# The last tile of a conditioned FFN worked by halves, with the turn of the tile before it moved ahead on TensorE

## The chip, the cores and the metric

One core of one Trainium2 chip runs the kernel. The metric is the device time of one execution in microseconds (us); of several runs the median is taken. The engines are named as in the profile: PE (TensorE matmuls), PEld (TensorE's loads of the stationary operand), DVE (VectorE), ACT (ScalarE), POOL (GpSimd), SP (the queue that issues every DMA here).

## The reference

`x` holds 128 batches of 32 tokens of width 256. A conditioning layer makes `h` from each batch, a quantized gated FFN follows, and `x` is added again.

```python
q_emb = relu(q @ W3 + b3)
z = (n * v + sum(v, axis=1)) * q_emb[:, None, :]
h = relu(z @ W2c + b2)
xq = quant(h)                             # rounded to 127 steps of the row's maximum
x1, x3 = split(xq @ w13.T, 2)             # 2 x 704 columns
gated = square(relu(x1)) * x3
inner = gated * rsqrt(mean(gated * gated) + eps) * norm_w
out = x + quant(inner) @ w2.T             # 704 -> 256
```

So each token's row of 704 gated values is squared and averaged, and searched for its largest normed value, before one of them can be rounded for the last product.

## The kernel before, in words

4096 tokens are 32 tiles of 128 tokens. Each engine runs its own hand-written program over "steps", one for each tile: steps 0 to 3 are written out, then comes a loop of four steps a round, then the steps to 34 are written out again (`run`, L264). In a step the engines work on several tiles at once: `COND_AHEAD`, `TURN_AHEAD`, `TURN_BEHIND` and `DOWN_BEHIND` say by how many tiles a piece of work runs ahead of or behind the step's own tile. Semaphores (`x1_ready`, `g_ready` and so on) count finished tiles, and `done(engine, sem, tile)` (L236) waits for the count. The order on an engine is the order in which the program is written; nothing reorders it.

One tile t passes these stages, each named by its tile in memory:

- PE, `up` (L442): 16 products of 352 columns in four groups of four. Groups 1 and 2 fill the two banks of `ps_x1`, groups 3 and 4 those of `ps_x3`. `x1_ready` and `x3_ready` are given when both banks are full.
- ACT (L555, L558): `r` = relu of `ps_x1` times a scale, `rr` = its square, 704 columns each.
- DVE, `gate` (L592): `g` = `ps_x3` times the scale times `rr`, 704 columns.
- ACT (L574): the sum of squares of `g` into `ss`, and the squares themselves into `gg`.
- DVE, `gate_floor` and `gate_peak` (L600, L608): a lower bound from `ss`, then the largest value of `gg` times the squared norm weights, into `squares`.
- POOL (L380, L390): `ss` plus eps, then `powers` = (peak, mean square) to the power -0.5.
- DVE, `gate_round` (L637): `gq` = `g` times power times norm weight, rounded to int8, in three pieces: 512 columns, 128 columns, and 64 columns doubled to 128 bytes. It runs in the step after.
- PE, `turn_gated` (L451): three transposes of pairs of int8 columns, into `ps_turn_g`.
- ACT, `leave_turn` (L544): copies the turned tile into `iqT`, 768 columns.
- PE, `down` (L460): 11 products of 256 columns over six blocks of `iqT`. DVE's `residual` (L652) adds `x` and makes `y`, and SP stores it (L308, L320).

In step s of the steady state PE does `up(s)`, the conditioning products and the turn of hidden tiles further on, `turn_gated(s-2)` and `down(s-3)`. `turn_gated(t)` waits for `gq` of tile t and for `iqT` of tile t-1, as `ps_turn_g` is one buffer, which ACT must have copied out. ACT does `r`, `rr`, hidden-tile work, the squares of `g`, and then `leave_turn(s-2)` as the last work of a step.

The end is written with exceptions already. In step 31 (`TILES - 1`) ACT copies tile 29 out after `rr` and before the squares (L567), and DVE makes `residual(28)` after the peak (L711). In step 33 PE does `down(30)` first and `turn_gated(31)` after it (L497, L501).

Of the kernel before, what the change touches and what calls it, by code (L numbers as in the profile page):

```python
# [37 lines left out]
P = 128  # L38
F32 = mybir.dt.float32
F32R = mybir.dt.float32r  # L40
F16 = mybir.dt.float16
I8 = mybir.dt.int8
# [4 lines left out]
QMAX = 127.0  # L47
# [16 lines left out]
def adaln_ffn_kernel(nc, x, x_turned, head, w_cond, b2, w13, w2, norm_w, out):  # L64
# [18 lines left out]
    with ExitStack() as ctx:  # L83
# [58 lines left out]
        floor = sb("floor", [P, 2])  # L142

        squares = sb("squares", [P, 2, 2])
        powers = sb("powers", [P, 2, 2])
# [9 lines left out]
        ps_out = psum("ps_out", [P, BANK])  # L155
        turn_h = ps_turn_h[:, 0:P]
        turn_g = ps_turn_g[:, 0:TURNS * P]

# [54 lines left out]
        y_ready = sem("y_ready")  # L213


        LAST = TILES - 1 + DOWN_BEHIND
# [41 lines left out]
        def product_bank(t):  # L258
            return ps_x1[:, 0, :] if t.first_is(TILES - 3) else ps_h[:, :] if t.first_is(TILES - 2) else ps_out[:, :]

        def slot(t):
# [63 lines left out]
        def _(pool):  # L325
# [44 lines left out]
            def step(s):  # L370
# [31 lines left out]
        def _(pe):  # L402
# [48 lines left out]
            def turn_gated(t):  # L451
# [6 lines left out]
                last.then_inc(turn_g_ready, 1)  # L458

            def down(t):  # L460
                if t.first_is(0):
                    pe.wait_ge(w2_rounded, CHUNKS)
                    pe.wait_ge(w2_split, WHOLE + 1)
                    pe.wait_ge(qemb_ready, 2)
                done(pe, iqT_ready, t)
                if t.ahead(3).live:
                    done(pe, y_ready, t.ahead(-1))
                elif t.first_is(TILES - 1):
                    done(pe, y_ready, t.ahead(-3))
                else:  # L470
                    done(pe, r_ready, Tile(0, TILES - 1))
                ps = product_bank(t)
                parts = [(k, w) for k in range(WHOLE) for w in (w2_hi, w2_lo)] + [(WHOLE, w2_hi)]
                for n, (k, w) in enumerate(parts):
                    last = pe.matmul(ps[:, 0:D], iqT[:, t.j, k, :], w[:, k, :], start=(n == 0), stop=(n == len(parts) - 1))  # L475
                last.then_inc(out_ready, 1)

            def step(s):
                cond = s.ahead(COND_AHEAD)
                if s.live:  # L480
                    for part, ps, emptied, ready in ((0, ps_x1, r_ready, x1_ready), (1, ps_x3, g_ready, x3_ready)):
                        done(pe, xqT_ready, s)
                        done(pe, emptied, s.ahead(-1))
                        up(s, part, 0, ps)
                        if s.first_is(0) and part == 1:
# [25 lines left out]
        def _(act):  # L511
# [32 lines left out]
            def leave_turn(t):  # L544
                done(act, turn_g_ready, t)
                act.activation(iqT[:, t.j, :, :].rearrange("p (k b) n -> p k b n", b=2),  # L546
                               turn_g.bitcast(I8).rearrange("p (k n b) -> p k b n", k=TURNS, b=2), ACT.Copy).then_inc(iqT_ready, 1)

            def step(s):
                t = s  # L550
                if t.live:
# [13 lines left out]
                if s.first_is(1):  # L565
                    round_down(WHOLE, CHUNKS)
                if s.first_is(TILES - 1):  # L567
                    leave_turn(s.ahead(-TURN_BEHIND))
                t = s
                if t.live:  # L570
# [3 lines left out]
                    act.activation(gg[:, t.j, :], g[:, t.j, :], ACT.Square, scale=H ** -0.5, accum_out=ss[:, t.j:t.j + 1]).then_inc(ss_ready, 1)  # L574
                if s.ahead(-TURN_BEHIND).live and not s.first_is(TILES - 1):
                    leave_turn(s.ahead(-TURN_BEHIND))
# [11 lines left out]
        def _(dve):  # L588
# [19 lines left out]
            def gate_peak(t):  # L608

                dve.tensor_tensor_reduce(out=gg[:, t.j, :], in0=gg[:, t.j, :], in1=normw_squared[:], scale=float(H) / QMAX ** 2,  # L610
                                         scalar=floor[:, t.j:t.j + 1], op0=ALU.mult, op1=ALU.max, accum_out=squares[:, t.j, 0:1]).then_inc(peak_ready, 1)

            def hidden_waits(t):
# [23 lines left out]
            def gate_round(t):  # L637
# [6 lines left out]
                for out, cols in ((gq[:, t.j, 0:PAIRED], slice(0, PAIRED)), (last_pairs[:, 0, :], slice(PAIRED, PAIRED + P))):  # L644
                    dve.scalar_tensor_tensor(out=out, in0=g[:, t.j, cols], scalar=powers[:, t.j, 0:1], in1=normw_rows[:, cols],  # L645
                                             op0=ALU.mult, op1=ALU.mult)
                cols = slice(PAIRED + P, H)
# [39 lines left out]

            def live_step(s):
                t = s.ahead(COND_AHEAD)
                gate(s)  # L690
# [12 lines left out]
                done(dve, floor_ready, s)  # L703
                if s.ahead(-DOWN_BEHIND).live and not s.first_is(TILES - 1):
                    residual(s.ahead(-DOWN_BEHIND))
# [3 lines left out]
                if s.first_is(1):  # L709
                    split_down_rest()  # L710
                if s.first_is(TILES - 1):  # L711
                    residual(s.ahead(-DOWN_BEHIND))

# [67 lines left out]
```

## Time and profile before

| what | value |
|---|---|
| time, median of 3 runs | 191.1 us (190.83 to 191.55) |
| time of the profiled execution | 190.88 us |
| its span, first to last instruction and transfer | 189.1 us |
| busy in the span: PE, DVE, ACT, POOL | 177.6, 163.2, 132.5, 102.5 us |

The profiled execution's time holds 1.8 us beside its span. All times below are us from the span's start, and of that execution. A row of the timeline is one instruction, or several alike in a row (x3). Matmuls are pipelined, so the start of one to the start of the next is what it costs, while its own duration also holds the way through the array. ACT and DVE start an instruction up to 0.1 us before the end of the one ahead, where it does not need its result.

### The profile page before, as it was taken

The numbers are of one execution on the slowest core, as the hardware profiler recorded it, in microseconds if no ns is written. First come the engines' busy times: TensorE is split into PE (matmuls) and PEld (weight loads), VectorE is DVE, ScalarE is ACT, GpSimd is POOL, SyncE is SP. The second block draws the span as 40 slices with busy tenths as digits, with TensorE's granted clock in tenths as the row PEclk, the third lists the DMA queues.
The fourth block names the chain that finished last, engine by engine and source line by source line (L and its number), as shares of the span: only waits on it lengthen the run. The fifth ranks groups of instructions, "written<-read, shape, count | busy, mean of one in ns | idle before, by whom it ended". The sixth has DMA issues, their size and how long they took to land.

```text
span 189.1 us, 4219 instructions
## 1 busy us (share of the span) xinstructions
PE 177.6 (94%) x1142; PEld 159.1 (84%) x1142; DVE 163.2 (86%) x426; ACT 132.5 (70%) x235; POOL 102.5 (54%) x234
## 2 busy tenths in 40 slices
PE   7997966899999999999999999999999999999873
PEld 3665855899989989999889989999889999999762
DVE  2275699998999899998999999999999999998881
ACT  2485864787778877776777887776777788887930
POOL 1168787655455566655455466664555555644230
PEclk9999999999999999999999999999999999999999
DMA  5954201121222222222211122222222111123212
GB/s 160 348 163 180 71 12 46 33 85 56 90 63 70 57 83 83 83 83 83 80 59 59 56 80 83 83 83 83 83 82 65 52 58 50 56 65 111 84 31 83
DMA packets 14845, 15.77 MB, mean 83 GB/s; under 512 B 1649, under 2 KB 13810, under 8 KB 14834
## 3 DMA queue, kind: packets, MB, share of 16 engines
q1 hardware_dynamic: 14834, 15.64, 26.7%
q8 instruction: 5, 0.08, 0.2%
q14 instruction: 6, 0.05, 0.1%
HBM read 11.44 MB, written 4.19 MB: 83 GB/s over the span
## 4 chain that ended last, share of the span: by engine, by line
PE 73%; POOL 7%; DVE 6%; issue 4%; ACT 4%; DVEq 0%; POOLq 0%
PE ps_x L448 35%; PE ps_out L475 20%; PE ps_h L432 14%; PE ps_turn_g L457 2%; DVE g L596 2%; POOL zT L362 2%; POOL zT L354 1%; ACT rr L558 1%; ACT r L555 1%; ACT iqT L546 1%; DVE gq L645 1%; POOL w_lo L337 1%; DVE gg L610 1%; POOL powers L390 1%; PE ps_turn_h L440 1%
## 5 line engine op out<-in xcount | busy, mean ns | idle before, releaser
L448 PE MATMUL ps_x<-w_hi,xqT 128*128 128x352 f32 x256 | 83.8, 328 | 2.3 <-DVE g L596 1.7
L448 PE MATMUL ps_x<-w_lo,xqT 128*128 128x352 f32 x256 | 82.4, 323 | 0.0
L390 POOL TENSOR_TENSOR powers<-squares,minus_half 128x2 f32<-128x2 f32 x32 | 22.6, 705 | 55.3 <-DVE squares L610 55.3
L448 PEld LDWEIGHTS ps_x<-w_hi,xqT 128*128 128x128 f32 x256 | 48.1, 188 | 4.0 <-issue 2.2
L574 ACT ACTIVATE gg<-g 128x704 f32<-128x704 f32 x32 | 25.4, 794 | 33.5 <-DVE g L596 33.5
L448 PEld LDWEIGHTS ps_x<-w_lo,xqT 128*128 128x128 f32 x256 | 48.1, 188 | 0.1
L475 PE MATMUL ps_out<-w_hi,iqT 128*128 128x256 f32 x180 | 46.7, 295 | 0.9 <-ACT iqT L546 0.9
L432 PE MATMUL ps_h<-w2c_sb,zT 128*128 128x256 f32 x128 | 36.0, 405 | 2.7 <-POOL zT L362 2.6
L475 PE MATMUL ps_out<-w_lo,iqT 128*128 128x256 f32 x150 | 37.1, 281 | 0.0
L475 PEld LDWEIGHTS ps_out<-w_hi,iqT 128*128 128x128 f32 x180 | 33.9, 188 | 1.3 <-ACT iqT L546 1.1
L645 DVE SCALAR_TENSOR_TENSOR gq<-g,powers,normw_rows 128x512 int8<-128x512 f32 x64 | 33.7, 565 | 0.9 <-POOL powers L390 0.5
L596 DVE SCALAR_TENSOR_TENSOR g<-ps_x,inv,rr 128x704 f32<-128x704 f32 x32 | 30.3, 947 | 2.1 <-ACT rr L558 1.5
L610 DVE CUSTOM_DVE_ANT_0 gg<-gg,normw_squared,floor 128x704 f32<-128x704 f32 x32 | 31.7, 989 | 0.1
L432 PEld LDWEIGHTS ps_h<-w2c_sb,zT 128*128 128x128 f32 x128 | 22.4, 193 | 9.3 <-POOL zT L362 6.9
L475 PEld LDWEIGHTS ps_out<-w_lo,iqT 128*128 128x128 f32 x150 | 28.3, 189 | 0.0
L555 ACT ACTIVATE r<-ps_x,inv 128x704 f32<-128x704 f32 x32 | 27.0, 842 | 1.4 <-PE ps_x L448 1.4
L546 ACT ACTIVATE iqT<-ps_turn_g 128x768 fp32r<-128x768 int8 x32 | 25.4, 794 | 3.2 <-PE ps_turn_g L457 3.2
L354 POOL TENSOR_TENSOR zT<-xT,qemb_n 128x256 f32<-128x256 f32 x31 | 22.4, 723 | 7.7 <-ACT qemb_n L530 7.2
L558 ACT ACTIVATE rr<-r 128x704 f32<-128x704 f32 x32 | 25.3, 791 | 1.0
L362 POOL TENSOR_TENSOR zT<-zT,total_q 128x256 f32<-128x256 f32 x31 | 19.6, 631 | 4.5
L649 DVE SCALAR_TENSOR_TENSOR gq<-g,powers,normw_rows 128x128 int8<-128x128 f32 x32 | 20.9, 654 | 0.0
L661 DVE SCALAR_TENSOR_TENSOR y<-ps_out,inv,x_res 128x256 f32<-128x256 f32 x30 | 14.5, 484 | 7.4 <-DVE floor L606 4.8
(61 smaller groups left out, 185.2 us busy)
## 6 DMA issues: line engine op xcount, KB each, us to landing
x_res<-x SPq DMA_DIRECT2D x32, 128.0 KB, 2.1
out<-y SPq DMA_DIRECT2D x32, 128.0 KB, 1.7
xT<-x_turned SPq DMA_DIRECT2D x31, 128.0 KB, 2.1
w_raw<-w SPq DMA_DIRECT2D x4, 352.0 KB, 5.9
w_raw<-w SPq DMA_DIRECT2D x1, 768.0 KB, 4.5
normw_rows<-norm_w SPq DMA_DIRECT2D x1, 352.0 KB, 5.9
head_sb<-head SPq DMA_DIRECT2D x1, 321.0 KB, 2.9
w2c_sb<-w_cond SPq DMA_DIRECT2D x1, 256.0 KB, 4.4
```

The source lines that it names most:

```text
L354: pool.tensor_tensor(zT[:, t.j, :, :, :], xT[:, t.q, :, :, :], qemb_n[:, :, batches].unsqueeze(3).to_broadcast([P, KD, PER, N]), ALU.mult) ...
L390: pool.tensor_tensor(powers[:, t.j, :], squares[:, t.j, :], minus_half[:], ALU.pow).then_inc(powers_ready, 1)
L432: last = pe.matmul(ps_h[:, 0:D], zT[:, t.j, k, :, :].rearrange("p b n -> p (b n)"), w2c_sb[:, k, :], start=(k == 0), stop=(k == KD - 1))
L448: last = pe.matmul(ps[:, bank, 0:HB], xqT[:, t.j, k, :], w[:, part, bank, k, :], start=(n == 0), stop=(n == len(parts) - 1))
L475: last = pe.matmul(ps[:, 0:D], iqT[:, t.j, k, :], w[:, k, :], start=(n == 0), stop=(n == len(parts) - 1))
L546: act.activation(iqT[:, t.j, :, :].rearrange("p (k b) n -> p k b n", b=2), turn_g.bitcast(I8).rearrange("p (k n b) -> p k b n", k=TURNS, b ...
L555: act.activation(r[:, t.j, :].rearrange("p (b n) -> p b n", b=2), ps_x1[:, :, 0:HB], ACT.Relu, scale=inv1[:, t.q:t.q + 1]).then_inc(r_read ...
L558: act.activation(rr[:, t.j, :], r[:, t.j, :], ACT.Square).then_inc(rr_ready, 1)
L574: act.activation(gg[:, t.j, :], g[:, t.j, :], ACT.Square, scale=H ** -0.5, accum_out=ss[:, t.j:t.j + 1]).then_inc(ss_ready, 1)
L596: dve.scalar_tensor_tensor(out=g[:, t.j, :].rearrange("p (b n) -> p b n", b=2), in0=ps_x3[:, :, 0:HB], scalar=inv1[:, t.q:t.q + 1], in1=rr ...
L610: dve.tensor_tensor_reduce(out=gg[:, t.j, :], in0=gg[:, t.j, :], in1=normw_squared[:], scale=float(H) / QMAX ** 2, scalar=floor[:, t.j:t.j ...
L645: dve.scalar_tensor_tensor(out=out, in0=g[:, t.j, cols], scalar=powers[:, t.j, 0:1], in1=normw_rows[:, cols], op0=ALU.mult, op1=ALU.mult)
```

## The change

On PE the turn of tile 29 moves from step 31, behind the last 16 up products, to the end of step 30, ahead of them. On ACT the copy of that turn moves to the front of step 31, ahead of `r` and `rr`. Tile 31, the last, is then worked in two halves of 352 columns: `r`, `rr`, the gating, the squares and the search for the peak each become two instructions, with semaphores of their own for the first half. On DVE the rounding of tile 30 stands between the two gating halves. POOL adds the two sums of squares, and one more DVE instruction applies the lower bound to the joined peak, in place of `gate_floor`. The rounding of tile 31 gives a semaphore after its first piece; PE turns its first two blocks into `ps_turn_g` and the third into `ps_turn_h`, ACT copies 512 and then 256 columns, and the last `down` starts on the first copy.

```diff
@@ POOL step
                     done(pool, ss_ready, t)
+                    if is_last(t):
+                        pool.wait_ge(ss_half_ready, 1)
+                        pool.tensor_tensor(ss[:, t.j:t.j + 1], ss_halves[:, 0:1], ss_halves[:, 1:2], ALU.add).then_inc(ss_joined, 1)
+                        pool.wait_ge(ss_joined, 1)
                     pool.tensor_tensor(squares[:, t.j, 1:2], ss[:, t.j:t.j + 1], eps_col[:], ALU.add).then_inc(var_ready, 1)
@@ PE
+            def turn_last_halves(t):
+                done(pe, iqT_ready, t.ahead(-1))
+                pe.wait_ge(gq_half_ready, 1)
+                pairs = gq[:, t.j, :].bitcast(F16)
+                for k in range(TURNS - 1):
+                    last = pe.transpose(turn_g[:, k * P:(k + 1) * P], pairs[:, k * P:(k + 1) * P], ident[:])
+                last.then_inc(turn_g_half_ready, 1)
+                done(pe, xqT_ready, t)
+                done(pe, gq_ready, t)
+                pe.transpose(turn_last, pairs[:, (TURNS - 1) * P:TURNS * P], ident[:]).then_inc(turn_g_ready, 1)
...
             def down(t):
-                done(pe, iqT_ready, t)
+                if is_last(t):
+                    pe.wait_ge(iqT_half_ready, 1)
+                else:
+                    done(pe, iqT_ready, t)
...
+                    if is_last(t) and (k, w) == (WHOLE - 1, w2_hi):
+                        done(pe, iqT_ready, t)
...
-                if s.ahead(-TURN_BEHIND).live and not s.first_is(TILES + 1):
+                if s.ahead(-TURN_BEHIND).live and not s.first_is(TILES - 1) and not s.first_is(TILES + 1):
                     turn_gated(s.ahead(-TURN_BEHIND))
                 if s.ahead(-DOWN_BEHIND).live:
                     down(s.ahead(-DOWN_BEHIND))
+                if s.first_is(TILES - 2):
+                    turn_gated(s.ahead(1 - TURN_BEHIND))
                 if s.first_is(TILES + 1):
-                    turn_gated(s.ahead(-TURN_BEHIND))
+                    turn_last_halves(s.ahead(-TURN_BEHIND))
@@ ACT
+            def last_step(t):
+                leave_turn(t.ahead(-TURN_BEHIND))
+                done(act, hb_ready, t)
+                for b, ready_in, squared, ready_out in ((0, x1_half_ready, r_half_ready, rr_half_ready), (1, x1_ready, r_ready, rr_ready)):
+                    cols = slice(b * HB, (b + 1) * HB)
+                    act.wait_ge(ready_in, 1 if b == 0 else t.index + 1)
+                    act.activation(r[:, t.j, cols], ps_x1[:, b, 0:HB], ACT.Relu, scale=inv1[:, t.q:t.q + 1]).then_inc(squared, 1)
+                    act.wait_ge(squared, 1 if b == 0 else t.index + 1)
+                    act.activation(rr[:, t.j, cols], r[:, t.j, cols], ACT.Square).then_inc(ready_out, 1)
...
+                    act.activation(gg[:, t.j, cols], g[:, t.j, cols], ACT.Square, scale=H ** -0.5, accum_out=ss_halves[:, b:b + 1]).then_inc(ready_out, 1)
+
+            def leave_turn_halves(t):
+                act.wait_ge(turn_g_half_ready, 1)
+                act.activation(iqT[:, t.j, 0:WHOLE - 1, :]...
+                done(act, turn_g_ready, t)
+                act.activation(iqT[:, t.j, WHOLE - 1:, :]...
@@ DVE
+            def peak_by_halves(t):
+                for b, squared in ((0, ss_half_ready), (1, ss_ready)):
...
+                    dve.tensor_tensor_reduce(out=gg[:, t.j, cols], in0=gg[:, t.j, cols], in1=normw_squared[:, cols], scale=float(H) / QMAX ** 2,
+                                             scalar=0.0 if b == 0 else peak_halves[:, 0:1], op0=ALU.mult, op1=ALU.max,
...
+                done(dve, var_ready, t)
+                dve.wait_ge(peak_joined, 1)
+                dve.scalar_tensor_tensor(out=squares[:, t.j, 0:1], in0=squares[:, t.j, 1:2], scalar=(QUANT_FLOOR / QMAX) ** 2, in1=peak_halves[:, 1:2],
+                                         op0=ALU.mult, op1=ALU.max).then_inc(peak_ready, 1)
...
             def live_step(s):
+                if is_last(s):
+                    gate_half(s, 0)
+                    gate_round(s.ahead(-1))
+                    gate_half(s, 1)
+                    peak_by_halves(s)
+                    residual(s.ahead(-DOWN_BEHIND))
+                    return
```

How the order moves is plain at three places. On PE, from the end of step 30 (the last products of `down(27)`, into `ps_out`) through the up products of tile 31 (into `ps_x`) to `down(28)`, the program before reads:

```order
L475 MATMUL ps_out<-w_lo,iqT 128x256
L475 MATMUL ps_out<-w_hi,iqT 128x256
L448 MATMUL ps_x<-w_hi,xqT 128x352 [waits r_ready,xqT_ready]
L448 MATMUL ps_x<-w_lo,xqT 128x352
...
L448 MATMUL ps_x<-w_hi,xqT 128x352 [waits g_ready,xqT_ready]
L448 MATMUL ps_x<-w_lo,xqT 128x352
...
L457 MATMUL ps_turn_g<-ident,gq 128x128 [waits gq_ready,iqT_ready]
L457 MATMUL ps_turn_g<-ident,gq 128x128 x2
L475 MATMUL ps_out<-w_hi,iqT 128x256 [waits y_ready,iqT_ready]
L475 MATMUL ps_out<-w_lo,iqT 128x256
```

and after the change:

```order
L516 MATMUL ps_out<-w_lo,iqT 128x256
L516 MATMUL ps_out<-w_hi,iqT 128x256
L481 MATMUL ps_turn_g<-ident,gq 128x128 [waits gq_ready,iqT_ready]
L481 MATMUL ps_turn_g<-ident,gq 128x128 x2
L472 MATMUL ps_x<-w_hi,xqT 128x352 [waits r_ready,xqT_ready]
L472 MATMUL ps_x<-w_lo,xqT 128x352
...
L472 MATMUL ps_x<-w_hi,xqT 128x352 [waits g_ready,xqT_ready]
L472 MATMUL ps_x<-w_lo,xqT 128x352
...
L516 MATMUL ps_out<-w_hi,iqT 128x256 [waits y_ready,iqT_ready]
L516 MATMUL ps_out<-w_lo,iqT 128x256
```

The turn of tile 29, with its waits for `gq` of tile 29 and `iqT` of tile 28, now stands ahead of the 16 up products instead of behind them.

On ACT, from the squares of tile 30 to the end of the program, before:

```order
L574 ACTIVATE gg,ss<-g 128x704 [waits peak_ready,g_ready]
L546 ACTIVATE iqT<-ps_turn_g 128x768 [waits turn_g_ready]
L555 ACTIVATE r<-ps_x,inv 128x704 [waits hb_ready,x1_ready]
L558 ACTIVATE rr<-r 128x704 [waits r_ready]
L546 ACTIVATE iqT<-ps_turn_g 128x768 [waits turn_g_ready]
L574 ACTIVATE gg,ss<-g 128x704 [waits peak_ready,g_ready]
L546 ACTIVATE iqT<-ps_turn_g 128x768 [waits turn_g_ready] x2
```

and after the change, where the two copies in a row are those of tiles 28 and 29:

```order
L646 ACTIVATE gg,ss<-g 128x704 [waits peak_ready,g_ready]
L591 ACTIVATE iqT<-ps_turn_g 128x768 [waits turn_g_ready] x2
L601 ACTIVATE r<-ps_x,inv 128x352 [waits x1_half_ready,hb_ready]
L603 ACTIVATE rr<-r 128x352 [waits r_half_ready]
L601 ACTIVATE r<-ps_x,inv 128x352 [waits x1_ready]
L603 ACTIVATE rr<-r 128x352 [waits r_ready]
L608 ACTIVATE gg,ss_halves<-g 128x352 [waits g_half_ready,peak_ready]
L608 ACTIVATE gg,ss_halves<-g 128x352 [waits g_ready]
L591 ACTIVATE iqT<-ps_turn_g 128x768 [waits turn_g_ready]
L612 ACTIVATE iqT<-ps_turn_g 128x512 [waits turn_g_half_ready]
L615 ACTIVATE iqT<-ps_turn_h 128x256 [waits turn_g_ready]
```

Four instructions of tile 31 became eight, and the copy of tile 29 went ahead of `r` and `rr`.

On DVE, from the gating of tile 31 to the first piece of the rounding of tile 31, before:

```order
L596 SCALAR_TENSOR_TENSOR g<-ps_x,inv,rr 128x704 [waits rr_ready,x3_ready]
L645 SCALAR_TENSOR_TENSOR gq<-g,powers,normw_rows 128x512 [waits powers_ready]
L645 SCALAR_TENSOR_TENSOR gq<-g,powers,normw_rows 128x128
L649 SCALAR_TENSOR_TENSOR gq<-g,powers,normw_rows 128x128
L606 TENSOR_SCALAR floor<-ss 128x1 [waits ss_ready]
L610 ISA gg,squares<-gg,normw_squared,floor 128x704 [waits floor_ready]
L610 ISA squares 128x1
L661 SCALAR_TENSOR_TENSOR y<-ps_out,inv,x_res 128x256 [waits x_res_loaded0,y_stored0,inv2_ready,out_ready]
L645 SCALAR_TENSOR_TENSOR gq<-g,powers,normw_rows 128x512 [waits powers_ready]
```

and after the change:

```order
L694 SCALAR_TENSOR_TENSOR g<-ps_x,inv,rr 128x352 [waits rr_half_ready,x3_half_ready]
L744 SCALAR_TENSOR_TENSOR gq<-g,powers,normw_rows 128x512 [waits powers_ready]
L744 SCALAR_TENSOR_TENSOR gq<-g,powers,normw_rows 128x128
L750 SCALAR_TENSOR_TENSOR gq<-g,powers,normw_rows 128x128
L694 SCALAR_TENSOR_TENSOR g<-ps_x,inv,rr 128x352 [waits rr_ready,x3_ready]
L704 ISA gg,peak_halves<-gg,normw_squared 128x352 [waits ss_half_ready]
L704 ISA peak_halves 128x1
L704 ISA gg,peak_halves<-gg,normw_squared,peak_halves 128x352 [waits peak_half_ready,ss_ready]
L704 ISA peak_halves 128x1
L709 SCALAR_TENSOR_TENSOR squares<-squares,peak_halves 128x1 [waits peak_joined,var_ready]
L762 SCALAR_TENSOR_TENSOR y<-ps_out,inv,x_res 128x256 [waits x_res_loaded0,y_stored0,inv2_ready,out_ready]
L744 SCALAR_TENSOR_TENSOR gq<-g,powers,normw_rows 128x512 [waits powers_ready]
```

The rounding of tile 30 (three `gq` rows) now stands between the two halves of the gating, the lower bound (`floor`) is gone, and the joined peak is one row more.

## Rows read from the trace of the kernel before

**Rows 1.** The page, part 4: the chain that ended last, by engine.
```profile
PE 73%; POOL 7%; DVE 6%; issue 4%; ACT 4%; DVEq 0%; POOLq 0%
```

**Rows 2.** Chain in order of time, its last 8 us: start us, us, what.
```profile
181.41 0.70 POOL powers L390
...
183.59 0.34 PE ps_turn_g L457 x3
...
183.95 0.82 ACT iqT L546
...
184.81 1.59 PE ps_out L475 x11
```

**Rows 3.** Timeline, PE: start us, us, engine, line, operation, out<-in [idle before <-releaser].
```profile
174.73 0.33 PE L448 MATMUL ps_x<-w_hi,xqT 128*128 128x352 f32 x1
...
177.15 0.32 PE L448 MATMUL ps_x<-w_lo,xqT 128*128 128x352 f32 x1
177.32 0.34 PE L457 MATMUL ps_turn_g<-ident,gq 128*128 128x128 f16 x3
...
178.75 0.28 PE L475 MATMUL ps_out<-w_hi,iqT 128*128 128x256 f32 x1
180.35 0.33 PE L457 MATMUL ps_turn_g<-ident,gq 128*128 128x128 f16 x3 [1.33 <-DVE gq L649]
180.49 0.37 PE L475 MATMUL ps_x<-w_hi,iqT 128*128 128x256 f32 x1
```

**Rows 4.** Timeline, ACT, steps 30 and 31.
```profile
175.61 0.79 ACT L546 ACTIVATE iqT<-ps_turn_g 128x768 fp32r<-128x768 int8 x1
176.30 0.84 ACT L555 ACTIVATE r<-ps_x,inv 128x704 f32<-128x704 f32 x1
177.18 0.79 ACT L558 ACTIVATE rr<-r 128x704 f32<-128x704 f32 x1
...
179.05 0.79 ACT L574 ACTIVATE gg<-g 128x704 f32<-128x704 f32 x1 [0.39 <-DVE g L596]
179.75 0.19 ACT L574 ACTIVATION_READ_ACCUMULATOR gg<-g 128x1 f32 x1
```

**Rows 5.** Timeline, DVE, steps 30 to 32.
```profile
175.63 0.35 DVE L649 SCALAR_TENSOR_TENSOR gq<-g,powers,normw_rows 128x128 int8<-128x128 f32 x1
...
178.07 0.95 DVE L596 SCALAR_TENSOR_TENSOR g<-ps_x,inv,rr 128x704 f32<-128x704 f32 x1 [0.64 <-ACT rr L558]
178.94 1.00 DVE L645 SCALAR_TENSOR_TENSOR gq<-g,powers,normw_rows 128x512 int8<-128x512 f32 x2
...
180.12 0.14 DVE L606 TENSOR_SCALAR floor<-ss 128x1 f32<-128x1 f32 x1
...
181.18 0.09 DVE L610 DVE_READ_ACCUMULATOR2_ANT squares<- 128x1 f32 x1
...
182.13 1.04 DVE L645 SCALAR_TENSOR_TENSOR gq<-g,powers,normw_rows 128x512 int8<-128x512 f32 x2 [0.47 <-POOL powers L390]
```

**Rows 6.** Groups by line and shape: xcount | busy us, mean ns | idle before.
```profile
L546 ACT ACTIVATE iqT<-ps_turn_g 128x768 fp32r<-128x768 int8 x32 | 25.4, 794 | 3.2 <-PE ps_turn_g L457 3.2
...
L645 DVE SCALAR_TENSOR_TENSOR gq<-g,powers,normw_rows 128x512 int8<-128x512 f32 x32 | 24.7, 771 | 0.9 <-POOL powers L390 0.5
...
L542 ACT ACTIVATE xqT<-ps_turn_h 128x256 fp32r<-128x256 int8 x32 | 12.2, 381 | 5.1 <-PE ps_turn_h L440 3.9
L645 DVE SCALAR_TENSOR_TENSOR gq<-g,powers,normw_rows 128x128 int8<-128x128 f32 x32 | 11.5, 359 | 0.0
```

**Rows 7.** Timeline, POOL, step 31.
```profile
182.18 0.19 POOL L392 TENSOR_TENSOR step<-squares,powers 128x1 f32<-128x1 f32 x1
182.44 0.51 POOL L395 TENSOR_TENSOR inv<-step,powers 128x1 f32<-128x1 f32 x1
```

**Rows 8.** Timeline, PE, the start of the kernel.
```profile
8.52 1.91 PE L407 MATMUL ps_x<-zeros 128*128 128x512 f16 x4
```

**Rows 9.** One stretch: us, engines' busy time (instructions), PEclk, DMA share, GB/s.
```profile
180.30:181.00 0.70, 0.65 (x7) 0.68 (x8) 0.70 (x1) 0.28 (x1) 0.00 (x0) 1.00 0.00 0
```

More of the change, by code:

```diff
@@ L142, in adaln_ffn_kernel @@
         floor = sb("floor", [P, 2])
+        ss_halves = sb("ss_halves", [P, 2])
+        peak_halves = sb("peak_halves", [P, 2])
         squares = sb("squares", [P, 2, 2])
@@ L156, in adaln_ffn_kernel @@
         turn_h = ps_turn_h[:, 0:P]
+        turn_last = ps_turn_h[:, 0:P]
         turn_g = ps_turn_g[:, 0:TURNS * P]
@@ L213, in adaln_ffn_kernel @@
         y_ready = sem("y_ready")
+        x1_half_ready = sem("x1_half_ready")
+        x3_half_ready = sem("x3_half_ready")
+        r_half_ready = sem("r_half_ready")
+        rr_half_ready = sem("rr_half_ready")
+        g_half_ready = sem("g_half_ready")
+        ss_half_ready = sem("ss_half_ready")
+        peak_half_ready = sem("peak_half_ready")
+        peak_joined = sem("peak_joined")
+        ss_joined = sem("ss_joined")
+        gq_half_ready = sem("gq_half_ready")
+        turn_g_half_ready = sem("turn_g_half_ready")
+        iqT_half_ready = sem("iqT_half_ready")
         LAST = TILES - 1 + DOWN_BEHIND
@@ L483, in step @@
                         done(pe, emptied, s.ahead(-1))
-                        up(s, part, 0, ps)
+                        half = up(s, part, 0, ps)
+                        if is_last(s):
+                            half.then_inc(x1_half_ready if part == 0 else x3_half_ready, 1)
                         if s.first_is(0) and part == 1:
@@ L547, in leave_turn @@
                                turn_g.bitcast(I8).rearrange("p (k n b) -> p k b n", k=TURNS, b=2), ACT.Copy).then_inc(iqT_ready, 1)
-            def step(s):
+            def last_step(t):
[7 more added lines that the diff above has]
+                    act.activation(rr[:, t.j, cols], r[:, t.j, cols], ACT.Square).then_inc(ready_out, 1)
+                done(act, peak_ready, t.ahead(-2))
+                for b, ready_in, ready_out in ((0, g_half_ready, ss_half_ready), (1, g_ready, ss_ready)):
+                    cols = slice(b * HB, (b + 1) * HB)
+                    act.wait_ge(ready_in, 1 if b == 0 else t.index + 1)
+                    act.activation(gg[:, t.j, cols], g[:, t.j, cols], ACT.Square, scale=H ** -0.5, accum_out=ss_halves[:, b:b + 1]).then_inc(ready_out, 1)
+            def leave_turn_halves(t):
+                act.wait_ge(turn_g_half_ready, 1)
+                act.activation(iqT[:, t.j, 0:WHOLE - 1, :].rearrange("p (k b) n -> p k b n", b=2),
+                               turn_g[:, 0:(TURNS - 1) * P].bitcast(I8).rearrange("p (k n b) -> p k b n", k=TURNS - 1, b=2), ACT.Copy).then_inc(iqT_half_ready, 1)
+                done(act, turn_g_ready, t)
+                act.activation(iqT[:, t.j, WHOLE - 1:, :], turn_last.bitcast(I8).rearrange("p (n b) -> p b n", b=2), ACT.Copy).then_inc(iqT_ready, 1)
+            def step(s):
+                if is_last(s):
+                    last_step(s)
+                    return
+                if s.first_is(TILES + 1):
+                    leave_turn_halves(s.ahead(-TURN_BEHIND))
+                    return
                 t = s
@@ L574, in step @@
                     act.activation(gg[:, t.j, :], g[:, t.j, :], ACT.Square, scale=H ** -0.5, accum_out=ss[:, t.j:t.j + 1]).then_inc(ss_ready, 1)
-                if s.ahead(-TURN_BEHIND).live and not s.first_is(TILES - 1):
+                if s.ahead(-TURN_BEHIND).live:
                     leave_turn(s.ahead(-TURN_BEHIND))
@@ L644, in gate_round @@
                 for out, cols in ((gq[:, t.j, 0:PAIRED], slice(0, PAIRED)), (last_pairs[:, 0, :], slice(PAIRED, PAIRED + P))):
-                    dve.scalar_tensor_tensor(out=out, in0=g[:, t.j, cols], scalar=powers[:, t.j, 0:1], in1=normw_rows[:, cols],
-                                             op0=ALU.mult, op1=ALU.mult)
+                    part = dve.scalar_tensor_tensor(out=out, in0=g[:, t.j, cols], scalar=powers[:, t.j, 0:1], in1=normw_rows[:, cols],
+                                                    op0=ALU.mult, op1=ALU.mult)
+                    if is_last(t) and cols.start == 0:
+                        part.then_inc(gq_half_ready, 1)
                 cols = slice(PAIRED + P, H)
@@ L703, in live_step @@
                 done(dve, floor_ready, s)
-                if s.ahead(-DOWN_BEHIND).live and not s.first_is(TILES - 1):
+                if s.ahead(-DOWN_BEHIND).live:
                     residual(s.ahead(-DOWN_BEHIND))
@@ L710, in live_step @@
                     split_down_rest()
-                if s.first_is(TILES - 1):
-                    residual(s.ahead(-DOWN_BEHIND))
             first = Tile(0, 0)
```

21 lines of the change are left out of this document (19 added, 2 removed).

## The prediction

> **What bounds the kernel now.** I read the page's chain first: PE carries 73% of it [rows 1], so over most of the span a change elsewhere is worth nothing. The change touches steps 30 to 34 only, though, and there the chain in order of time leaves PE. Its last 8 us run through one tile, 31: POOL's power, the rounding, PE's three transposes, ACT's copy of 768 columns, the 11 down products [rows 2]. I then read the timelines of PE, ACT and DVE over the same stretch [rows 3 to 5]. The reader is to see that PE is full until 178.75 and then waits, and that ACT ends the copy of tile 28 at 175.61 + 0.79 = 176.40 and goes straight into `r` of tile 31 [rows 4]. So the end is set by how early the up products of tile 31 start, and by how long its path is from there. I take five terms along that path.
>
> **Term 1, the moved turn: +1.87 us.** Before, the up products of tile 31 start at 174.73 [rows 3]. Now the turn of tile 29 stands ahead of them on PE, and it waits for two things. `gq` of tile 29 is done at 175.63 + 0.35 = 175.98 [rows 5]. `iqT` of tile 28 is done at 176.40 [rows 4], and nothing in the change makes it earlier: on ACT the copy still follows the squares of tile 30. PE is in order, so the 16 products queue behind that wait. A copy's end to PE's next matmul is 0.04 us (183.95 + 0.82 to 184.81) [rows 2], and the turn's first transpose to the next product is 0.14 us [rows 3]. I make the turn start at 176.46 and the products at 176.60, 1.87 us late. What was hidden, a turn amid full PE work, now stands on the path; no work of PE is left to cover it.
>
> **Term 2, the front by halves: -1.20 us.** Before, from the first up product to the gating takes 178.07 - 174.73 = 3.34 us [rows 3, 5]. Now: the products are 0.161 us apart (174.73 to 177.15 in 15 steps), and one ends some 0.33 us after its start. The first bank of x1 is full at 176.60 + 3 x 0.161 + 0.33 = 177.41. But ACT has the copy of tile 29 first: the turn ends at 176.46 + 0.34, the copy runs from 176.83 to 177.62, and the next instruction can start 0.1 us before its end, at 177.52. For a half-wide instruction I take the slope between widths: on ACT (794 - 381) / 512 = 0.81 ns a column, on DVE (771 - 359) / 384 = 1.07 ns [rows 6]. So 352 columns fewer save 0.285 us on ACT and 0.37 us on DVE, and half of `r` takes 0.84 - 0.285 = 0.56, half of `rr` 0.51 [rows 4]. The first half of `rr` ends at 178.61. The first bank of x3 needs 12 products: 176.60 + 11 x 0.161 + 0.33 = 178.70. The first gating half starts at 178.74, 2.14 us behind the first product. The second halves of `r` and `rr` end near 179.6, hidden under the rounding of tile 30 on DVE.
>
> **Term 3, gating to peak: +0.34 us.** Before, 178.07 to the read-out of the peak at 181.18 + 0.09 is 3.20 us [rows 5]. Now DVE has the first gating half (a slot of 178.94 - 178.07 - 0.37 = 0.50), then the rounding of tile 30 (180.12 - 178.94 = 1.18), then the second half (0.95 - 0.37 = 0.58). Behind it ACT squares the second half: 0.03 to start, and 179.75 + 0.19 - 179.05 - 0.285 = 0.61 [rows 4]. Then 0.05 to start and 0.59 for the second half of the search. Sum 3.54 us. The rounding that used to hide the squares of tile 31 now stands between the two halves, so only the first half of squares and search is hidden.
>
> **Term 4, the join: +0.19 us.** One DVE instruction of one column behind the read-out: 0.04 us to start and 0.15, the length of the `floor` row [rows 5], which was off the path. POOL's added sum of two columns has to be covered: it starts with the second search half, takes 0.19 as the one-column row beside it does, and the eps row follows; both end with the search if POOL isn't held up. `residual(28)` comes behind that, in the time of POOL's power, as before.
>
> **Term 5, the back by halves: -0.81 us.** Before, the rounding starts at 182.13 and the first product at 184.81, 2.68 us later [rows 2, 5]. Now PE starts on the first piece of 512 columns: 0.77 [rows 6], 0.16 to the transposes (183.43 to 183.59), two transposes 0.28, 0.02, a copy of 512 columns 0.82 - 0.21 = 0.61, 0.04: 1.88 us. The third transpose can start 1.30 + 0.16 us behind the rounding's start and the second copy is done by 2.2 us, while the ninth product, which waits for it, comes at 1.88 + 8 x 0.12 = 2.84: hidden. `down(30)` stands ahead of that turn on PE. Its copy now waits behind both square halves on ACT, so it ends near 183.9, just ahead of the transposes near 184.2: hidden, with 0.3 us to spare.
>
> **Sum.** 1.87 - 1.20 + 0.34 + 0.19 - 0.81 = +0.39 us, the same +0.4 for the last product, `y`, its store and the span's end, as the SP queue has its stores in the same order. Against the profiled execution's 190.88 us that is 191.3; it lies 0.2 under the median of the runs, so I put it on the median: 191.1 + 0.4 = **191.5 us**. A measurement of this kernel can tell about 0.5%, 0.96 us, from no change.
>
> **Unknown costs and their ends.** Five half-wide instructions are on the path (`r`, `rr`, gating, squares, search). If they kept no fixed part, each would be 0.1 shorter, -0.5 in all; if each carried another 0.1 us of start and semaphores, +0.5. I take the slope, the nearest rows. POOL's joined sum runs beside the second search half, with two SBUF inputs on DVE. Row 182.18 was started 0.05 us after such a DVE instruction and took 0.19; row 182.44, started later under the same one, took 0.51 [rows 7]. Here both are let go by the same accumulator read, as in the first row, so I take 0.19.
>
> **A rule against it.** The Trainium skill (SBUF: State Buffer, Who interferes with whom) says that DVE with two SBUF inputs and a POOL instruction that reads SBUF exclude each other, and the second to start waits to the end of the first. By that rule the row of 0.51 agrees and the row of 0.19, started second, does not.
>
> **The rivals.** *POOL held up:* the sum is held until 0.05 us behind the search, as the row of 0.51 ends 0.05 behind the 512 columns that began at 182.13 [rows 5 to 7]. Then 0.07 to the next POOL instruction and 0.19 for eps put the joined peak, which needs eps, 0.31 behind the search instead of 0.05: +0.26, in sum +0.65, 191.8 us. For it is the 0.51 row, against it the 0.19 row. *No wait on PE:* if the copy of tile 28 were done when PE comes to the turn, term 1 would be 0.15 and the sum -1.3 us: 189.8 us. Against it is the ACT timeline, where that copy cannot start before the squares of tile 30, at 175.6 [rows 4]; only a much faster ACT in step 30 would do it. *TensorE falls to its lower level (the other side):* in the new pause PE starts nothing from 174.6 to 176.46, 1.86 us. If the clock fell in it, the up products would go at the pace of the kernel's start, where 512 columns go by every 0.43 us (1.2 GHz) [rows 8]: 0.29 us for 352 instead of 0.161, and 12 of them, +1.6 us on the gating's start: +2.0, 193.1 us. It decides if a pause of 1.86 us is enough and one of 1.60 is not: before, nothing starts from 178.75 to 180.35, and the granted clock stays at 1.00 and the first products 0.12 to 0.2 us apart [rows 3, 9]. The Trainium skill (TensorE: Matmul & The Clock Gate, What's actually happening) says that the array's default is the lower clock, and that idling brings it back to it; no row here shows such a fall once the work has begun. *Half-wide instructions dear:* all at the upper end, with POOL held up as well: +0.39 + 0.5 + 0.26 = +1.15, 192.2 us.
>
> **How the numbers follow.** Forecast, near +0.4 (-0.1 to +0.9): 0.64. POOL held up, near +0.65: 0.18. Half-wide instructions dear, near +1.15: 0.09. Clock, near +2: 0.04. No wait on PE, near -1.3: 0.05. Slower by over 0.96 us: the clock, most of the dear case, and a twentieth of the first two: 0.15. Faster by over 0.96: 0.05. The rest, 0.80, is the same. The range goes from the forecast's lower end less the scatter of the median (191.1 - 0.1 - 0.2 = 190.8) to the dear case with the same (192.2 + 0.2 = 192.4); what is left out is the clock, the missing wait and the thin tails of the others.
>
> **What would show it.** PE: a wait of some 1.7 us ended by ACT's copy, ahead of the up products of tile 31, whose first starts near 176.6. DVE: the first gating half near 178.7, straight into the rounding of tile 30, the second half near 180.4, the joined peak near 182.5. The rounding of tile 31 near 183.3 (182.13 before) and the first product of the last `down` near 185.2 (184.81). The prediction is wrong in its main step if the up products start before 176, and wrong in a size if the rounding-to-product time isn't near 1.9 us.

## The result, and the profile after

| | before | after |
|---|---|---|
| time, median of 17 runs each | 191.04 us | 192.15 us |
| ratio after to before, 95% interval | | 1.0052 (1.0033 to 1.007) |
| profiled execution: time | 190.88 us | 191.99 us |
| its span | 189.1 us | 189.6 us |
| outside the span (time less span) | 1.78 us | 2.39 us |

The change makes the kernel 1.1 us slower, of which the span holds only half: 0.5 us. The other 0.5 to 0.6 us lie around the span: time less span has a median of 1.8 us over the runs of the kernel before and of 2.33 over those after. In some runs of every kernel here (two of 17 of the changed one, seven of ten of the front halves alone further down) the granted clock is 1 to 2% lower and the span up to 2 us longer, while the time outside the span stays; so spans are those of profiled executions where no median is named, and the time outside is a median over all runs of a kernel.

The page of the changed kernel: span, busy time, and the chain that ended last.

```profile
span 189.6 us, 4233 instructions
...
PE 177.8 (94%) x1142; PEld 159.0 (84%) x1142; DVE 163.6 (86%) x429; ACT 133.2 (70%) x240; POOL 102.9 (54%) x235
...
PE 74%; POOL 6%; DVE 6%; ACT 4%; issue 3%; POOLq 0%; DVEq 0%
```

PE's share of the chain hardly moves (73% [rows 1] to 74%). Its timeline on PE, to be set against [rows 3]:

```profile
174.51 0.28 PE L516 MATMUL ps_out<-w_hi,iqT 128*128 128x256 f32 x1
176.36 0.34 PE L481 MATMUL ps_turn_g<-ident,gq 128*128 128x128 f16 x3 [1.57 <-ACT iqT L591]
176.51 0.41 PE L472 MATMUL ps_x<-w_hi,xqT 128*128 128x352 f32 x1
176.76 0.32 PE L472 MATMUL ps_x<-w_lo,xqT 128*128 128x352 f32 x1
176.92 0.32 PE L472 MATMUL ps_x<-w_hi,xqT 128*128 128x352 f32 x1
...
180.66 0.33 PE L481 MATMUL ps_turn_g<-ident,gq 128*128 128x128 f16 x3
...
184.34 0.27 PE L490 MATMUL ps_turn_g<-ident,gq 128*128 128x128 f16 x2 [0.39 <-DVE gq L744]
184.87 0.22 PE L494 MATMUL ps_turn_h<-ident,gq 128*128 128x128 f16 x1 [0.26 <-DVE gq L750]
185.30 0.38 PE L516 MATMUL ps_out<-w_hi,iqT 128*128 128x256 f32 x1 [0.21 <-ACT iqT L612]
```

The row of 176.36 is the turn of tile 29: an idle of 1.57 us ended by ACT's `iqT`, which is the copy of tile 28. The up products behind it start at 176.51 instead of 174.73. At 184.34 and 184.87 stand the turn's two pieces, and the last `down` starts at 185.30 (184.81 in [rows 2]). ACT, to be set against [rows 4]:

```profile
175.51 0.79 ACT L591 ACTIVATE iqT<-ps_turn_g 128x768 fp32r<-128x768 int8 x1
176.74 0.81 ACT L591 ACTIVATE iqT<-ps_turn_g 128x768 fp32r<-128x768 int8 x1 [0.43 <-PE ps_turn_g L481]
177.50 0.56 ACT L601 ACTIVATE r<-ps_x,inv 128x352 f32<-128x352 f32 x1
178.09 0.50 ACT L603 ACTIVATE rr<-r 128x352 f32<-128x352 f32 x1
...
181.03 0.50 ACT L608 ACTIVATE gg<-g 128x352 f32<-128x352 f32 x1 [0.99 <-DVE g L694]
...
181.53 0.79 ACT L591 ACTIVATE iqT<-ps_turn_g 128x768 fp32r<-128x768 int8 x1
184.65 0.60 ACT L612 ACTIVATE iqT<-ps_turn_g 128x512 fp32r<-128x512 int8 x1 [2.33 <-PE ps_turn_g L490]
```

The copy of tile 28 ends at 176.30, then comes 0.43 us of waiting for the turn, the copy of tile 29, and only at 177.50 the first half of `r`, which before began, whole, at 176.30. DVE, to be set against [rows 5]:

```profile
178.74 0.58 DVE L694 SCALAR_TENSOR_TENSOR g<-ps_x,inv,rr 128x352 f32<-128x352 f32 x1 [1.41 <-PE ps_x L472]
179.24 1.01 DVE L744 SCALAR_TENSOR_TENSOR gq<-g,powers,normw_rows 128x512 int8<-128x512 f32 x2
180.16 0.35 DVE L750 SCALAR_TENSOR_TENSOR gq<-g,powers,normw_rows 128x128 int8<-128x128 f32 x1
180.42 0.58 DVE L694 SCALAR_TENSOR_TENSOR g<-ps_x,inv,rr 128x352 f32<-128x352 f32 x1
...
181.66 0.61 DVE L704 CUSTOM_DVE_ANT_0 gg<-gg,normw_squared,peak_halves 128x352 f32<-128x352 f32 x1 [0.22 <-ACT gg L608]
182.20 0.08 DVE L704 DVE_READ_ACCUMULATOR2_ANT peak_halves<- 128x1 f32 x1
182.39 0.16 DVE L709 SCALAR_TENSOR_TENSOR squares<-squares,peak_halves 128x1 f32<-128x1 f32 x1
...
183.42 1.04 DVE L744 SCALAR_TENSOR_TENSOR gq<-g,powers,normw_rows 128x512 int8<-128x512 f32 x2 [0.33 <-POOL powers L414]
```

Read from the top: first gating half, the three pieces of the rounding of tile 30 (two in a row), second gating half, then the second half of the search, which waited for ACT, its read-out, the joined peak, and the rounding of tile 31 at 183.42 (182.13 before). POOL, to be set against [rows 7]:

```profile
181.70 0.20 POOL L402 TENSOR_TENSOR ss<-ss_halves 128x1 f32<-128x1 f32 x1 [3.00 <-ACT gg L608]
181.98 0.34 POOL L404 TENSOR_TENSOR squares<-ss,eps_col 128x1 f32<-128x1 f32 x1
182.69 0.69 POOL L414 TENSOR_TENSOR powers<-squares,minus_half 128x2 f32<-128x2 f32 x1 [0.37 <-DVE squares L709]
```

The added sum took 0.20 us, started 0.04 us behind the search of 181.66. The eps row started later under the same search and took 0.34: it ended at 182.32, 0.05 behind the search's 182.27.

### The profile page after: what moved, and what is told of

The parts are those of the page before. It is cut to its first block, busy times and chain, and to the rows that moved or that the text cites. A ratio compares the mean times of both kernels' runs of the same rounds, so it can differ in the third digit from the quotient of the medians.

```text
span 189.6 us, 4233 instructions
## 1 busy us (share of the span) xinstructions
PE 177.8 (94%) x1142; PEld 159.0 (84%) x1142; DVE 163.6 (86%) x429; ACT 133.2 (70%) x240; POOL 102.9 (54%) x235
## 4 chain that ended last, share of the span: by engine, by line
PE 74%; POOL 6%; DVE 6%; ACT 4%; issue 3%; POOLq 0%; DVEq 0%
PE ps_x L472 36%; PE ps_out L516 20%; PE ps_h L456 14%; PE ps_turn_g L481 2%; POOL zT L382 2%; DVE g L668 1%; POOL zT L374 1%; DVE gq L744 1%; POOL w_lo L357 1%; ACT r L629 1%; ACT rr L632 1%; DVE gg L682 1%; POOL powers L414 1%; PE ps_turn_h L464 1%; ACT iqT L591 1%
## 5 line engine op out<-in xcount | busy, mean ns | idle before, releaser
L646 ACT ACTIVATE gg<-g 128x704 f32<-128x704 f32 x31 | 24.6, 794 | 33.0 <-DVE g L668 33.0
L682 DVE CUSTOM_DVE_ANT_0 gg<-gg,normw_squared,floor 128x704 f32<-128x704 f32 x31 | 30.7, 990 | 0.1
L668 DVE SCALAR_TENSOR_TENSOR g<-ps_x,inv,rr 128x704 f32<-128x704 f32 x31 | 29.3, 946 | 1.4 <-ACT rr L632 0.8
L629 ACT ACTIVATE r<-ps_x,inv 128x704 f32<-128x704 f32 x31 | 26.1, 842 | 1.2 <-PE ps_x L472 1.2
L632 ACT ACTIVATE rr<-r 128x704 f32<-128x704 f32 x31 | 24.5, 791 | 1.0
L591 ACT ACTIVATE iqT<-ps_turn_g 128x768 fp32r<-128x768 int8 x31 | 24.6, 794 | 0.4 <-PE ps_turn_g L481 0.4
```

Of the source, the lines that this page charges most:

```text
L629: act.activation(r[:, t.j, :].rearrange("p (b n) -> p b n", b=2), ps_x1[:, :, 0:HB], ACT.Relu, scale=inv1[:, t.q:t.q + 1]).then_inc(r_read ...
L632: act.activation(rr[:, t.j, :], r[:, t.j, :], ACT.Square).then_inc(rr_ready, 1)
L668: dve.scalar_tensor_tensor(out=g[:, t.j, :].rearrange("p (b n) -> p b n", b=2), in0=ps_x3[:, :, 0:HB], scalar=inv1[:, t.q:t.q + 1], in1=rr ...
```

## The experiments

All are compared with the kernel before, run on the same chip beside them. Three take the change apart, eight look for the 0.5 us outside the span, and the last uses what came of both.

**The turn put back.** Only the place of turn 29 on PE and of its copy on ACT is undone; the copy goes behind the second half of `rr`, ahead of the squares:

```diff
-                if s.ahead(-TURN_BEHIND).live and not s.first_is(TILES - 1) and not s.first_is(TILES + 1):
+                if s.ahead(-TURN_BEHIND).live and not s.first_is(TILES + 1):
                     turn_gated(s.ahead(-TURN_BEHIND))
...
-                if s.first_is(TILES - 2):
-                    turn_gated(s.ahead(1 - TURN_BEHIND))
...
             def last_step(t):
-                leave_turn(t.ahead(-TURN_BEHIND))
                 done(act, hb_ready, t)
...
+                leave_turn(t.ahead(-TURN_BEHIND))
                 done(act, peak_ready, t.ahead(-2))
```

> The changed kernel with the turn of tile 29 put back behind the up products of tile 31 on PE, and its copy put behind the second half of rr on ACT; all halves stay. Theory of the prediction (term 1 is a real wait, but the rounding of tile 30 needs its powers, which come at 178.3 whatever PE does): the up products start at 174.6, the first gating half near 177.5, the rounding of tile 30 at 178.3 instead of 179.2, so only 0.95 of the 1.87 us come back: first product of the last down near 184.35, span 188.7, time 191.2. Rival F (the full 1.87 us come back): span 187.8, time 190.3. Rival Z (nothing, as the moved turn frees ACT by as much): 192.1.

Measured: 191.15 us, ratio 0.9985 (0.9956 to 1.0014), span 188.6. Its DVE rows, the POOL row that releases the second of them, and the first product of the last `down`:

```profile
177.46 0.58 DVE L692 SCALAR_TENSOR_TENSOR g<-ps_x,inv,rr 128x352 f32<-128x352 f32 x1
178.26 1.04 DVE L742 SCALAR_TENSOR_TENSOR gq<-g,powers,normw_rows 128x512 int8<-128x512 f32 x2 [0.22 <-POOL powers L414]
...
179.49 0.57 DVE L692 SCALAR_TENSOR_TENSOR g<-ps_x,inv,rr 128x352 f32<-128x352 f32 x1
...
182.47 1.04 DVE L742 SCALAR_TENSOR_TENSOR gq<-g,powers,normw_rows 128x512 int8<-128x512 f32 x2 [0.33 <-POOL powers L414]
```

```profile
177.54 0.69 POOL L414 TENSOR_TENSOR powers<-squares,minus_half 128x2 f32<-128x2 f32 x1 [1.55 <-DVE squares L680]
```

```profile
184.35 0.38 PE L516 MATMUL ps_out<-w_hi,iqT 128*128 128x256 f32 x1 [0.21 <-ACT iqT L610]
```

The first gating half is 1.28 us earlier than in the changed kernel, but the rounding of tile 30 waits for its powers (177.54 + 0.69) and is only 0.98 earlier. The last `down` starts at 184.35, as expected, 0.95 us earlier. So the moved turn costs 0.95 us at the last `down`, and 1.0 us by the medians of the spans (189.8 and 188.8). The up products come 1.9 us late, but only half of that can be had back: without the moved turn the rounding of tile 30 still cannot start before its powers. The full return (rival F) and no return (rival Z) both fall.

**The front halves alone.** As above, and tile 31 is rounded, turned, copied and multiplied whole (the `..._halves` functions of PE and ACT are not called).

> The front halves alone: r, rr, gating, squares, search and join of tile 31 by halves, but the turn of tile 29 in its old place, and tile 31 rounded, turned, copied and multiplied whole. Theory (terms 2 to 4 without term 1 lose, as the rounding of tile 30, between the gating halves, waits for its powers): rounding of tile 31 at 182.47 as with the turn put back, 0.34 later than before; first product of the last down 2.68 us behind, at 185.15; span 189.4 to 189.6. Outside: 2.2 us if the front halves carry it, 1.8 if the back halves do; time 191.8 or 191.4. Rival (the front halves gain on their own): rounding of tile 31 before 182.1, time under 191.0.

Measured: span 189.5, outside 2.29 us, time 192.89 us (ratio 1.0065, 1.0032 to 1.0097). That median tells little, as said with the result, so the rows decide. Its last turn and the first product of its last `down`, on PE:

```profile
183.97 0.33 PE L481 MATMUL ps_turn_g<-ident,gq 128*128 128x128 f16 x3 [0.91 <-DVE gq L738]
185.20 0.38 PE L511 MATMUL ps_out<-w_hi,iqT 128*128 128x256 f32 x1 [0.90 <-ACT iqT L584]
```

Expected were 185.15, and 184.81 was before: without the moved turn the front halves still lose 0.4 us. The rounding of tile 31 starts at 182.53 there (182.13 before), although the first gating half starts at 177.50 (178.07 before). The three parts add up: from before, 184.81, the front halves bring the last `down` to 185.20, the back halves on top of them to 184.35, which is the kernel with the turn put back, and the moved turn to 185.30; that is +0.39 - 0.85 + 0.95 = +0.49 us. The time outside comes with the front halves: 2.29 us with them alone, 1.95 with the back halves alone, below.

**The back halves alone**, with semaphores that the prelude had already used once:

```diff
+        gq_half_ready = ident_ready
+        turn_g_half_ready = w13_rounded[0][1]
+        iqT_half_ready = w13_rounded[0][0]
...
                 if s.first_is(TILES + 1):
-                    turn_gated(s.ahead(-TURN_BEHIND))
+                    turn_last_halves(s.ahead(-TURN_BEHIND))
```

> The kernel before with the back by halves alone: the rounding of tile 31 gives its first piece early, the turn and the copy go in two pieces, the last down starts on the first; the three semaphores it needs are reused ones. Theory (term 5 is worth 0.8 us whatever stands in front): rounding of tile 31 at 182.1 as before, first product of the last down 1.88 us later at 184.0, span 188.3, time 190.3. Rival (down(30), or PE, is in the way, since here it is not late): less than 0.4 us of gain, 190.7 or more.

Measured: 190.85 us, ratio 0.999 (0.9956 to 1.0024), span 188.5. The end of its chain in order of time:

```profile
180.68 1.37 PE ps_x L499 x11
182.05 1.32 PE ps_h L499 x11
183.37 0.14 PE ps_turn_g L473 x2
...
183.53 0.60 ACT iqT L575
...
184.18 1.59 PE ps_out L499 x11
```

The first product stands at 184.18, 0.63 us earlier than before, not 0.81. The rounding starts at 182.13 as before, so by the forecast's 0.77 + 0.16 us its first piece is there for PE by 183.06, but `down(29)` and `down(30)` hold PE until 183.2, and the turn's two transposes follow: the rival's mechanism is there, and takes 0.2 of the 0.8 us. This kernel also has 1.95 us outside the span, so the time gains 0.2 us, which cannot be told from none. The time is the rival's, the span is nearer to the theory.

**The time outside the span.** Twelve new semaphores were the first suspect. One kernel is the one before with 12 more declared and not used, one is the changed kernel with the 12 replaced by used ones:

```diff
+        unused = [sem(f"unused{n}") for n in range(12)]
```

> The kernel before with 12 more semaphores declared and never used; the instructions are the same. Question: the changed kernel lost 0.5 us in the span, but 1.1 us in time; what lies outside the span grew from 1.8 to 2.4 us. Theory S (each semaphore that a kernel declares is paid for outside the span, about 0.05 us for each of the 12 new ones): span 189.1 us as before, time +0.6 us, about 191.6. Rival U (only a semaphore that is used costs, or the added instructions do): no change, 191.0. Rival N (it is scatter of the span's start and end): no change either, and the changed kernel's 0.6 us would come and go from run to run.

> The changed kernel, same instructions in the same order, but its 12 new semaphores are replaced by 12 that the prelude has already used once (the waits count to 2). Theory S: span 189.6 as in the changed kernel, what lies outside back at 1.8 us, time 191.5. Rival I (the added instructions cost outside the span, by their loading): time stays at 192.1 with 2.4 us outside the span. Rival N: anything between.

Measured: 191.31 us (ratio 0.9999, 0.9973 to 1.0025) with 1.79 outside, and 192.17 us (1.0052, 1.0025 to 1.0078) with 2.30 outside. My theory falls on both sides: neither do spare semaphores cost, nor does taking the new ones out return anything. Then program length, and single instructions at a program's end:

```diff
-        LOOP_FROM, LOOP_TO = 4, TILES - 2 - SUM_AHEAD
+        LOOP_FROM, LOOP_TO = 4, TILES - 2 - SUM_AHEAD - UNROLL
```

> The kernel before with one round of its loop fewer, so that four more steps are written out and every engine's program is longer (PE by 120 instructions, DVE 52, POOL 28, ACT 24, SP 12); what runs is the same work. Question: what makes 2.3 us outside the span in the changed kernel out of 1.8, now that 12 unused semaphores gave 1.79 and reused ones 2.30. Theory L (length of a program, as the chip must load it): outside grows by far more than 0.5 us, or by a step. Rival P (what is added near the program's end, not the length): outside stays at 1.8 us. The span may move by some tenths through its four steps without loop instructions.

```diff
+            for n in range(5):
+                act.activation(spare[:, n:n + 1], r[:, 0, 0:1], ACT.Copy)
```

> The kernel before with five one-column copies into a spare tile added behind ACT's last copy, at a time when ACT has nothing to do. The changed kernel has five records more on ACT. Theory A (outside time follows ACT's instructions): outside 2.1 to 2.3 us, span as before. Rival: outside 1.8 us, and the cost sits with DVE, POOL or the waits.

> The kernel before with three one-column fills of a spare tile added at the end of DVE's program, behind the last y. The changed kernel has three records more on DVE. Theory D (outside time follows DVE's instructions): outside 2.0 to 2.3 us, span as before, as the fills lie under the last store. Rival: outside 1.8 us.

> The kernel before with 14 one-column fills of a spare tile added at the end of POOL's program, where POOL is idle from 183 us on: as many as the changed kernel has records more on all engines. Theory C (any added instruction costs some 0.04 us outside): outside 2.3 us, time 191.6. Rival (an engine's own, not the count): outside 1.8 us, time 191.1.

| kernel | outside, median us (least to most) | time | ratio (95%) |
|---|---|---|---|
| one loop round fewer | 1.78 (1.74 to 1.83) | 190.21 | 0.9959 (0.9943 to 0.9975) |
| five more on ACT | 1.89 (1.80 to 2.42) | 191.24 | 1.0003 (0.9983 to 1.0023) |
| three more on DVE | 1.78 (1.74 to 1.81) | 191.01 | 0.999 (0.9962 to 1.0018) |
| 14 more on POOL | 1.80 (1.76 to 1.83) | 191.13 | 1.0003 (0.9973 to 1.0033) |

A longer program as such is out, and so are a few instructions more at the end of DVE's or POOL's program. ACT's five scatter up to the changed kernel's figure. The next run puts the changed kernel's own last steps elsewhere in all programs, by the same edit of the loop:

> The changed kernel with one round of its loop fewer: the same work, four steps more written out. Question: the changed kernel and its variants have 2.3 us outside the span, the kernel before 1.8, and neither semaphores, nor a longer program, nor single added instructions on ACT, DVE or POOL have given it so far. Theory T (it comes from what the last steps do or how they end): outside stays at 2.3 us; span shorter by the 0.9 us that the same edit took from the kernel before; time 191.2. Rival Q (it depends on where in the program the last steps come to lie, not on what they are): outside back at 1.8 us, time 190.7.

Measured: 190.75 us (0.9963, 0.9931 to 0.9994), 1.81 us outside. So the 0.5 us are not the work of the last steps: the same steps end with 1.8 us when the program ahead of them is written out further. Against the kernel before with the same loop (190.21) the change costs 0.54 us, and 0.55 by the medians of the spans (188.95 and 188.4): about what the span showed. The last run shifts ACT's program alone:

```diff
+            act.wait_ge(zeros_ready, 1)
+            for n in range(24):
+                act.activation(spare[:, n:n + 1], zeros[:, 0:1], ACT.Copy)
             act.wait_ge(b2_ps_ready, 1)
```

> The changed kernel with 24 one-column copies into a spare tile added early in ACT's program, in the 3.8 us in which ACT waits for its first work; the other engines' programs are as in the changed kernel. With one loop round fewer the changed kernel had 1.8 us outside the span again, so the 2.3 us go with where the last steps lie in a program; its kernels with 236, 239 and 240 records on ACT had 1.95, 2.29 and 2.34 us, with 235 it is 1.8. Theory W (it is ACT's program in which the place matters): outside back at 1.8 us, span 189.8 as in the changed kernel, time 191.6. Rival V (another engine's place, or the lengths of all together): outside stays at 2.3 us, time 192.1.

Measured: 191.96 us (1.0063, 1.0039 to 1.0087), 2.06 us outside. Half of the excess goes, half stays: ACT's program takes part. Whether another engine's does too, or another shift of ACT's would bring back the rest, no run shows. Nor is it shown whether the 0.5 us lie ahead of the span or behind it, and by what means the programs' layout changes them; the cause stays open.

**A kernel faster than both.** One loop round fewer had gained 0.9 us by itself. So the loop is written out whole, with the back halves alone:

```diff
-            with engine.Fori(0, rounds) as i:
-                for c in range(LOOP_FROM, LOOP_FROM + UNROLL):
-                    step(Tile(i, c))
-            for s in range(LOOP_FROM + UNROLL * rounds, LAST + 1):
+            for s in range(LOOP_FROM, LAST + 1):
```

> The kernel before with the back halves alone (reused semaphores) and its loop written out, all 35 steps one after another. One round fewer took 0.9 us from the span; four steps take 5.37 + 5.04 + 5.21 + 5.45 = 21.07 us in a round of the loop and 4 x 5.05 = 20.2 written out, so five rounds are worth 4.3 us. Theory: span 188.9 - 4.3 = 184.6, time 186.4. Rival (a program so long has to wait for its instructions to be loaded): less than 3 us of gain, or slower.

Measured: 186.52 us, ratio 0.9737 (0.9672 to 0.9802), span 184.8, 1.82 us outside. The theory held, and the rival (less than 3 us) fell: it is 2.6% faster than before, by four runs with an interval of 2.0 to 3.3%. Against the back halves alone the loop's part is 188.9 - 184.7 = 4.2 us by the medians of the spans, and 188.5 - 184.8 = 3.7 by the profiled executions. Two of the steps written out are longer than the 5.05 us of the others: 5.37 us (65.10 to 70.47, from gating to gating) and 5.35 (141.16 to 146.51); why is not shown.

## Why the prediction held, and where it did not

The time, 192.15, lies in the range and on the forecast's side, but 0.65 us above the 191.5. That it lies in the range is luck: the range reached to 192.4 for half-wide instructions that might be dear, which they were not, and so covered a cost that no term named. "Slower by over 0.96 us", which had 0.15, is what came (1.11). Term by term, with the executions set on each other at step 30, where the changed kernel's happened to be 0.1 us ahead, as it had been from the first tiles on (third gating at 29.62, 29.71 before):

| term | forecast | measured | from |
|---|---|---|---|
| 1, the moved turn | +1.87 | +1.88 | up products at 176.51 for 174.73, and the 0.1 |
| 2, the front by halves | -1.20 | -1.11 | 178.74 - 176.51 = 2.23 for 3.34 |
| 3, gating to peak | +0.34 | +0.34 | 182.28 - 178.74 = 3.54 for 3.20 |
| 4, the join | +0.19 | +0.27 | 182.55 - 182.28 |
| 5, the back by halves | -0.81 | -0.80 | 185.30 - 183.42 = 1.88 for 2.68 |
| sum of the five | +0.39 | +0.58 | 185.30 - 184.81 = 0.49, and the 0.1 |
| around the span | 0 | +0.5 to 0.6 | 2.33 for 1.8, medians |

- Term 1 held as told, and the turn put back shows that it is a real wait. What the term does not say is that half of it can't be had back, as the powers of tile 30 stand right behind.
- Term 2 is 0.09 short: behind the pause the first product took 0.25 us to the second instead of 0.16.
- Terms 3 and 5 held to 0.01 us; the forecast's own rows give -0.80 for term 5 and 176.44 for term 1's turn, where it writes -0.81 and 176.46. In the changed kernel `down(30)` was out of the way of the turn, as forecast (an idle of 0.39 ahead of it); in the back halves alone it was not, which the sum could not show.
- Term 4 is 0.08 short: the joined peak, which waits for two semaphores, started 0.11 us behind the read-out, not 0.04.
- *POOL held up* did not come: the sum started 0.04 us behind the search and took 0.20. The eps row, started under the search, ended 0.05 behind it, 182.32, and so 0.04 behind the read-out. The joined peak waits for both; the chain names the read-out as what released it, but up to 0.04 of the 0.08 that term 4 is short may be the eps row's. The rule of the Trainium skill (SBUF: State Buffer, Who interferes with whom), that the second to start waits, agrees with the eps row (0.34 us) and not with the sum.
- *TensorE falls to its lower level* did not come either: after 1.85 us without a start the up products came 0.16 us apart from the second on (176.76, 176.92), and the granted clock of that stretch reads 1.00, its upper level:

```profile
176.30:179.20 2.90, 2.84 (x20) 2.84 (x21) 1.49 (x4) 2.40 (x6) 1.08 (x3) 1.00 0.30 90
```

The columns of that stretch are the busy time of PE, PEld, DVE, ACT and POOL, then PE's clock, the DMA share and GB/s.
- *No wait on PE* did not come: 1.57 us idle.
- *Half-wide instructions dear* did not come: `r` took 0.56 and 0.54 us, `rr` 0.50, the gating 0.58, for forecasts of 0.56, 0.51 and 0.58.
- The step that failed is the sum's last one, that the time follows the span's end: "the same +0.4 for the last product, `y`, its store and the span's end". The span's end did follow (+0.5). The time did not follow the span: it grew by another 0.5 to 0.6 us outside, a term that the sum put at nothing without saying so. Of its cause the runs show only that it comes with the front halves and goes when more of the loop is written out.

## What to carry to other kernels

A step that moves ahead of other work on an in-order engine takes its waits with it: look up when each thing it waits for is ready, before asking what it frees. Ask of a stage split in halves what stands between them. The back halves, with nothing of another tile between, gained 0.63 to 0.85 us. The front halves started the gating 0.57 us earlier and still lost 0.4: the rounding of tile 30, which waits for its own powers, stood between them, and the second half's squares and search came behind it. That the rounding's place is what costs is read from the rows; no run moves it elsewhere. And read the time beside the span: half of this loss was in no row of the trace.

## What was not expected of the hardware

- The time outside the span was 2.33 us in the changed kernel and 1.81 when one more round of its loop was written out, with the same last steps and the same work. In the kernel before, the same edit left it at 1.78.
- A round of the four-step loop cost 0.9 us more than the same four steps written out (21.07 against 20.2 us from gating to gating), and the five rounds written out took about 4 us from the span (3.7 to 4.2). The program, 35 steps written out instead of 19, left the time outside at 1.82 us; inside, two steps took 0.3 us more than the others.
